# The row maximum of a causal diagonal chunk on VectorE: one fused masked reduction, or an add on 128 columns and a plain reduction

### Which function is being tuned?

```python
scores = jnp.einsum('bhqd,bhkd->bhqk', q, k) * scale
causal = jnp.tril(jnp.ones((Tx, Tx), dtype=bool))
scores = jnp.where(causal[None, None], scores, jnp.float32(-jnp.inf))
attn = jax.nn.softmax(scores, axis=-1)      # exp(scores - rowmax) / sum
out = jnp.einsum('bhqk,bhkd->bhqd', attn, v)
```

### What does the change do?

A diagonal chunk was handled by one fused operation, which added the mask to the whole chunk and took the maximum along the row. Now VectorE adds the triangle to the last 128 columns of the chunk, in place in PSUM, raises a new semaphore `max_hidden`, waits for it, and reduces the whole chunk with the same plain maximum that chunks of the past use.

```diff
@@ attention: semaphores
-         pool_step, dve_step, o_step, arr_step, first_arr, pads_ready, pad_step, causal) = (sem(n) for n in (
+         pool_step, dve_step, o_step, arr_step, first_arr, pads_ready, pad_step, causal, max_hidden) = (sem(n) for n in (
@@ VectorE: maximum(hd, x)
                     row = k["pmax"][:, ck, t:t + 1]
                     if ck == t // 4:
-                        dve.tensor_tensor_reduce(out=mxp[x % 2][:, 0:w], in0=mxp[x % 2][:, 0:w], in1=mask_qk[:, W - w:W], scale=1.0,
-                                                 scalar=LOWEST, op0=ALU.add, op1=ALU.max, accum_out=row).then_inc(max_taken, 1)
-                    else:
-                        dve.tensor_reduce(row, mxp[x % 2][:, 0:w], AX.X, ALU.max).then_inc(max_taken, 1)
+                        block = mxp[x % 2][:, w - P:w]
+                        dve.tensor_tensor(block, block, mask_qk[:, W - P:W], ALU.add).then_inc(max_hidden, 1)
+                        dve.wait_ge(max_hidden, hd * BT + (t + 1))
+                    dve.tensor_reduce(row, mxp[x % 2][:, 0:w], AX.X, ALU.max).then_inc(max_taken, 1)
```

More of the change, by code:

```diff
@@ L458, in attention @@
          mcol_ready, m_turned, mrow_ready, mrow2_ready, score_ps, exp_done, av_done, o_taken, o_turned, att_ready,
-         pool_step, dve_step, o_step, arr_step, first_arr, pads_ready, pad_step, causal) = (sem(n) for n in (
+         pool_step, dve_step, o_step, arr_step, first_arr, pads_ready, pad_step, causal, max_hidden) = (sem(n) for n in (
              "proj_done", "raw_ready", "arr_ready", "qk_turned", "khi_ready", "klo_ready", "qa_ready", "qa2_ready", "qb_ready",
              "max_ps", "max_taken", "mcol_ready", "m_turned", "mrow_ready", "mrow2_ready", "score_ps", "exp_done", "av_done",
-             "o_taken", "o_turned", "att_ready", "at_pool_step", "at_dve_step", "o_step", "arr_step", "first_arr", "pads_ready", "pad_step", "causal"))
+             "o_taken", "o_turned", "att_ready", "at_pool_step", "at_dve_step", "o_step", "arr_step", "first_arr", "pads_ready", "pad_step", "causal", "max_hidden"))
         def next_half(g, b):
```

### What did one profiled run look like?

The page is one execution under the profiler, slowest core; times in us unless marked ns, Lnnn a source line. Parts: engine busy times, 40 slices in busy tenths (PEclk is TensorE's granted clock), DMA queues, the critical chain, the costliest instruction groups (busy, mean ns, idle before and its releaser), DMA issues. The chain is left out here.

```text
span 1014.5 us, 19524 instructions
## 1 busy us (share of the span) xinstructions
PE 926.2 (91%) x6790; PEld 736.9 (73%) x6790; DVE 598.0 (59%) x1509; ACT 446.3 (44%) x1014; POOL 324.2 (32%) x647
## 2 busy tenths in 40 slices
PE   5576899999999999999999999999697999999998
PEld 2455677777776776776776776667486888888887
DVE  2746466666666666566666666663867555555555
ACT  2222455455554554554554554544441332333232
POOL 2020454454454553553553563222410110111010
PEclk9677799999999999999999999999888999999999
DMA  8000000000000000000000000002001001010002
GB/s 237 1 0 1 1 1 2 2 2 1 2 2 1 2 1 2 1 1 2 1 1 2 1 2 2 1 1 76 0 1 63 1 1 63 0 62 0 0 0 83
DMA packets 16324, 15.80 MB, mean 16 GB/s; under 512 B 5488, under 2 KB 12912, under 8 KB 16240
## 3 DMA queue, kind: packets, MB, share of 16 engines
q1 hardware_dynamic: 16240, 14.69, 4.7%
HBM read 12.59 MB, written 2.10 MB: 14 GB/s over the span
## 5 line engine op out<-in xcount | busy, mean ns | idle before, releaser
L661 ACT ACTIVATE prob<-sc 128x512 f32<-128x512 f32 (+3 forms) x384 | 185.3, 492 | 157.9 <-PE sc L553 152.7
L530 PE MATMUL mxp<-kst,qa 112*128 112x512 f32 (+2 forms) x384 | 149.7, 393 | 21.4 <-DVE pmax L773 15.0
L770 DVE CUSTOM_DVE_ANT_0 mxp<-mxp,mask_qk 128x128 f32<-128x128 f32 (+3 forms) x256 | 125.8, 491 | 72.0 <-PE mxp L531 72.0
L552 PE MATMUL sc<-qa,kst 114*128 114x512 f32 (+2 forms) x384 | 151.5, 395 | 4.1 <-ACT prob L661 0.6
L773 DVE TENSOR_REDUCE pmax<-mxp 128x1 f32<-128x512 f32 x128 | 88.5, 691 | 97.1 <-PE mxp L531 97.1
L553 PE MATMUL sc<-qb,kst 112*128 112x512 f32 (+2 forms) x384 | 134.6, 351 | 0.0
L707 POOL TENSOR_TENSOR qa<-qa,nothing 48x512 fp32r<-48x512 f32 x64 | 66.2, 1035 | 210.0 <-ACT qa L647 210.0
L531 PE MATMUL mxp<-kst,qb 112*128 112x512 f32 (+2 forms) x384 | 133.2, 353 | 0.0
L530 PEld LDWEIGHTS mxp<-kst,qa 112*128 112x128 f32 x384 | 73.9, 192 | 64.2 <-issue 51.5
L565 PE MATMUL acc<-prob,vst 128*32 128x128 f32 x2304 | 111.5, 279 | 5.6 <-ACT prob L661 5.1
L1171 DVE TENSOR_TENSOR hm<-sg,pc 128x512 f32<-128x512 f32 x64 | 43.8, 687 | 117.6 <-ACT sg L1093 117.6
(11 more groups left out here) (181 smaller groups left out, 1710.7 us busy)
## 6 DMA issues: line engine op xcount, KB each, us to landing
gu<-in_guT SPq DMA_DIRECT2D x8, 512.0 KB, 4.9
xT<-in_xT SPq DMA_DIRECT2D x4, 512.0 KB, 8.1
xin<-in_x SPq DMA_DIRECT2D x4, 512.0 KB, 11.0
dn<-in_dnT SPq DMA_DIRECT2D x8, 256.0 KB, 5.1
out_h<-h SPq DMA_DIRECT2D x4, 512.0 KB, 2.9
wkr<-in_W_krope SPq DMA_DIRECT2D x1, 512.0 KB, 5.0
wqx<-in_W_qrope SPq DMA_DIRECT2D x1, 256.0 KB, 5.3
wo<-in_W_o SPq DMA_DIRECT2D x1, 256.0 KB, 2.8
```

The lines of the kernel that those rows point to most:

```text
L530: pe.matmul(out[:, 0:full], qa[0:ROWS, r, q], keys, start=True, stop=False)
L552: pe.matmul(out[:, left:W], kst[:, r, key], qa[:, r, q], start=True, stop=False)
L661: act.activation(prob[:, u, lo:W], sc[u % 2][:, lo:W], ACT.Exp, scale=SCALE).then_inc(exp_done, 1)
L770: dve.tensor_tensor_reduce(out=mxp[x % 2][:, 0:w], in0=mxp[x % 2][:, 0:w], in1=mask_qk[:, W - w:W], scale=1.0, scalar=LOWEST, op0=ALU.add, ...
```

### How fast was the old version?

| what | value |
|---|---|
| time, median of three runs | 1014.48 us |
| the profiled execution: time / span in the profile | 1016.34 us / 1014.5 us |
| TensorE (PE) busy | 926.2 us, 91% of the span |
| VectorE (DVE) busy | 598.0 us, 59% |
| ScalarE (ACT) busy | 446.3 us, 44% |
| GpSimd (POOL) busy | 324.2 us, 32% |
| granted TensorE clock, mean | 0.958 of full speed |
| L770, the fused masked maximum, 256 times | 125.8 us busy on VectorE |
| L773, the plain maximum, 128 times | 88.5 us busy on VectorE |

### What was predicted before the run?

TensorE was taken to bound the attention, with VectorE lacking slack at M0. The last chunk's 8 us and some 0.1 us 16 times were put together at about 8 us, giving 1022.5 us, range 1016 to 1029 us.

### Faster or slower?

Run time went up by 1.3%.

The kernel with the change took 1027.48 us, the median of four runs (1026.28 to 1027.95), against 1014.35 us before (1012.96 to 1015.1). The ratio is 1.0129, with a 95% interval of 1.0112 to 1.0147: 13.1 us slower. The profiled execution took 1027.95 us, with a span of 1026.2 us. TensorE's clock is not the cause: its granted clock was 1.00 of full speed, the upper level of 2.4 GHz, from 125 to 670 us both before and after.

What follows compares the result with a forecast made beforehand.

Steps and rivals of the forecast that it cites:

- The price of a split chunk: On VectorE, each diagonal chunk: reduction as long as the fused operation, add about 294 ns, accumulator read gone; net 0.2 to 0.27 us.
- VectorE's 50 to 70 us, most of them into idle time: Over all 256 diagonal chunks VectorE works 50 to 70 us more, most of it falling into its idle time.
- About 0.25 us in each of 32 slots, 8 us: Last chunk of each head, before M0: about 0.25 us per slot, 8 us in all if TensorE has no slack there.
- The forecast's own other case: At M0: if it had slack in most slots, the time would stay at 1015 us; chance of within 0.2%: 0.10.
- The chunk before also frees its buffer later, some 0.1 us, 16 times: Chunk before the last, in slots without a late projection: its buffer is freed some 0.1 us later, 16 times.
- The other side that was named: At M0: the fused operation's read delays more than it shows, so the new pair ends sooner; about 1011 us; chance of faster 0.06.

### Why the prediction had the direction and the range, and not the place

In this part X0 to X11 are a head's twelve chunks of maxima, M0 is TensorE's turn of the finished column, `mx` is the first of VectorE's three small operations before M0, and a slot is the time from one M0 to the next. In a slot TensorE also does three, two or no projections for a later head; 30 slots were compared, 13, 7 and 10 of these kinds.

The main cause of the 13.1 us: the add lengthens each diagonal chunk on VectorE by up to 0.27 us, and at a few chunks of a head that comes out at TensorE, because a score chunk for the maxima can't be computed until the reduction two chunks earlier has freed its buffer. With the add left out the kernel took 1007.44 us, against 1027.48 with it; with the add narrowed to 8 columns, from 292 to 167 ns, it took 1017.4. The 30 slots alone were 12.8 us longer with the change, 4.9 us with the narrow add and 5.9 us shorter with none.

- **The price of a split chunk: right.** Forecast were a reduction equal to the fused operation, an add of 294 ns, and 0.2 to 0.27 us net. Measured: 692 and 692 ns at 512 columns, 292 ns, and 0.27 us at the last chunk.
- **VectorE's 50 to 70 us, most of them into idle time: right.** Its busy time rose by 57.1 us; the kernel lost 13.1.
- **"About 0.25 us in each of 32 slots, 8 us" at the last chunk: this step failed.** With the last chunk alone split the kernel took 1016.25 us, and the 30 inner slots lost 2.4 us. In slots with three projections the next operation, `mx`, ended 0.02 to 0.04 us after a GpSimd operation in all 13 slots, before and after the change and in that run: the end of the chain was tied to GpSimd, and `mx` shrank from 0.44 to 0.17 us as it started later. In the other slots M0 had about 0.13 us of slack (0.77 us from the start of `mx` to M0 before, 0.64 after). The forecast had read TensorE's waits at M0 as lack of slack on VectorE; they were in the slots where GpSimd set the time. The forecast's own other case, slack at M0 and a time of 1015 us, comes near what the last chunk does alone; it was not the whole, since the loss arose at other chunks.
- **"The chunk before also frees its buffer later, some 0.1 us, 16 times": right in kind and much too small.** With the three middle diagonal chunks alone split the kernel took 1022.1 us, and 30 slots lost 7.2 us: X9 waits for the buffer of X7 and X11 for that of X9. The forecast had it in slots without a late projection alone; it was in all, 0.19 us with three projections, where it is the whole loss, and 0.28 us in the others. X9 had 0.14 us to spare before the change, and the add took 0.27.
- **What the forecast left out:** the first four chunks of a head, which are all diagonal and come one after another, with two more VectorE operations of 0.69 us each between them. In the ten slots without projections six of the chunks X2 to X11 waited for their buffer already before the change. There VectorE works without a pause from X1 to X4 with the change, X5 starts 0.70 us later, and 0.43 us stay at the slot's end. With these four alone split the kernel took 1018.39 us, and only those ten slots were longer.

So the terms of 8 us and of under 2 us stand against 2.4 and 7.2 us, and the 4.4 us of the first four had no term. The forecast's sum does not come out either: 8 and 1.6 us make 9.6, or 5.6 if only half of the slots have no slack at M0, and not the 8 us that it went on with. The range held since the total was 13 us where 8 had been forecast; that it came so near was luck, a term too large beside one too small and one missing. The other side that was named, a fused operation whose accumulator read holds up the chain at M0, is no fancy: without the add `mx` came 0.07 us earlier in slots with three projections, which put it ahead of a GpSimd operation, and these slots became 0.33 us shorter. The add cost more than that.

### What carries over to other kernels?

With two buffers between a producer and a consumer, look up for each chunk which reduction frees its buffer and how long after that the chunk starts. Where it starts at once (after 0.15 us here) the added time goes straight through, and where it starts later only that much of it is hidden: an engine that is idle a third of the time has no slack inside a run of chunks that follow each other closely. Look at the slots that have the least other work for the bottleneck engine first; the ten of 30 without projections carried 7.8 of the 12.8 us. And before a wait is put down to an engine's load, look whether the operation that ends it is itself longer than its form takes elsewhere.

### What did the runs show of the hardware?

A VectorE operation on 8 columns took 0.17 us in some slots and 0.44 us in others, and what ended late with it was a GpSimd operation. Before the change (timeline of the slot's end):

```profile
423.97 0.88 POOL L481 TENSOR_TENSOR ros<-raw,sin 128x128 f32<-128x128 f32 x2
...
424.44 0.44 DVE L778 TENSOR_TENSOR mx<-pmax 128x8 f32<-128x8 f32 x1
```

It ended at 424.88 us, GpSimd's pair of operations at 424.85; after the change 429.48 and 429.45 us. Started earlier it lasted longer, and its end came at the same distance behind GpSimd's. The Trainium skill, "SBUF — State Buffer", section "Who interferes with whom", says that a VectorE instruction with two SBUF inputs contends with a GpSimd instruction that reads SBUF, and that the order of issue decides which one blocks. Both are such here, and the ends agree with it. So does the kernel without the add: in all 13 slots with three projections `mx` started 0.02 us before the second operation of GpSimd's pair and took 0.17 us, and the VectorE operation behind it took 0.32 us instead of 0.17 and ended 0.03 us after GpSimd. In the six other kernels `mx` started after that operation had begun and ended 0.02 to 0.04 us behind its end in every one of these slots. No run moved the GpSimd operation alone, so the tie is shown and its cause argued.

A chunk that TensorE has to wait for pays a little more than its wait: X9's two matmuls followed each other by 0.25 us (425.33 and 425.58) in a slot with three projections after the change, and by 0.17 us (420.81 and 420.98) before. X9 was 0.12 us late there, X10 0.20 us. The weight load of the first of the two started 0.03 us before it after the change (425.30) and 0.18 us before (420.63). With the add narrowed to 8 columns X9 was on time and only just released: again 0.03 us (422.89 and 422.92) and 0.26 us between the two matmuls (422.92 and 423.18), and these slots, 0.06 us longer, show no other delay before X10. So what costs is likely that the weight load no longer runs ahead; no run tried that alone.
